# Routing weights transposed on TensorE and spread expert by expert, with a new written order for the first block

### Which function is being tuned?

```python
logits = x @ router_w                                  # 8 experts
probs = jax.nn.softmax(logits, axis=-1)
topk_w, topk_idx = jax.lax.top_k(probs, 2)
topk_w = topk_w / jnp.sum(topk_w, axis=-1, keepdims=True)
h = jax.nn.silu(einsum('td,edh->teh', x, w_gate)) * einsum('td,edh->teh', x, w_up)
y = jnp.einsum('teh,ehd->ted', h, w_down)
combine = zeros((T, 8)).at[arange(T)[:, None], topk_idx].add(topk_w)
routed = jnp.einsum('te,ted->td', combine, y)
shared = (silu(x @ sw_gate) * (x @ sw_up)) @ sw_down
return routed + shared
```

### What was edited?

The weights (tokens on partitions, 8 experts along the row) are transposed on TensorE, two transposes per unit, into 8 partitions of PSUM bank 5; ScalarE copies them to `combine_t`; the scratch now holds 8 rows of 256 tokens per unit, and `spread` has each expert's 256 weights side by side. The bank's other users get waits for that copy. The written order of the first block is new on every engine and its loop runs one round fewer, being cut at another place. The second block is untouched.

```diff
--- before.py
+++ after.py
@@ -97,7 +97,7 @@
     UT = 2
     UTOK = UT * P
     UNITS = BATCH * TILES // UT
-    FIRST, LAST = -2, BATCH + 3
+    FIRST, LAST = -2, BATCH + 2
 
     with Phase(nc) as ctx:
         gla = ExitStack()
@@ -121,7 +121,7 @@
         hs, hf = msb("hs", [P, 2, UTOK]), msb("hf", [P, 2, UTOK])
         h = [msb("h_hi", [P, 2, UTOK], F32R), msb("h_lo", [P, 2, UTOK], F32R)]
         acc = msb("acc", [P, UT, D])
-        spread = msb("spread", [P, UTOK, EXPERTS])
+        spread, combine_t = msb("spread", [P, EXPERTS, UTOK]), msb("combine_t", [EXPERTS, UTOK])
         mstats, mmv = msb("stats", [P, UT, 6]), msb("mv", [P, UT, 2])
         mvar, mrs, mnb = msb("var", [P, UT]), msb("rs", [P, UT]), msb("nb", [P, UT])
         router, r2 = msb("router", [P, DC, EXPERTS]), msb("r2", [P, DC, 2 * EXPERTS], F32R)
@@ -176,6 +176,7 @@
         LG = ps[:, 0, 0:UT * 2 * EXPERTS].rearrange("p (t e) -> p t e", t=UT)
         Y, PST = ps[:, 2, 0:D], ps[:, 2, 0:V]
         A, O, KT, T = ps[:, 3, :], ps[:, 4, 0:V], ps[:, 5, 0:QK], ps[:, 5, 0:V]
+        WT = ps[0:EXPERTS, 5, 0:UTOK].rearrange("e (t i) -> e t i", t=UT)
         MX = ps[:, 6, :].rearrange("p (c i) -> p c i", c=DC)
         LAST_UNITS = UNITS - UT
 
@@ -218,6 +219,7 @@
         in_later, later_split = (ctx.semaphore("later_w_" + n) for n in ("in", "hi"))
         in_router, r2_ready = ctx.semaphore("moe_in_router"), ctx.semaphore("moe_r2_ready")
         mx_ps, lg_ps, gu_ps, dn_ps = msig("mx_ps", 1), msig("lg_ps", 1), msig("gu_ps", PLANES), msig("dn_ps", PLANES)
+        wt_ps, wt_act = msig("wt_ps", 1), msig("wt_act", 1)
         mx_hi, lg_act, ratio_act = msig("mx_hi", 1), msig("lg_act", 1), msig("ratio_act", 1)
         hs_act, h_hi, y_act = msig("hs_act", PLANES), msig("h_hi", PLANES), msig("y_act", 1)
         mx_lo, hf_v, h_lo, acc_v = msig("mx_lo", 1), msig("hf_v", PLANES), msig("h_lo", PLANES), msig("acc_v", 1)
@@ -231,7 +233,7 @@
 
         def bank_of(engine, signal, b, n):
 
-            if 0 <= b < (UNITS if signal is lg_act else BATCH):
+            if 0 <= b < (UNITS if signal in (lg_act, wt_act) else BATCH):
                 engine.wait_ge(signal.sem, signal.at(b, n))
 
         block = ctx.enter_context(nc.Block())
@@ -251,12 +253,12 @@
 
             def unit_weights(u):
 
-                sp.wait_ge(comb_v.sem, comb_v.at(u, 1))
-                sp.dma_start(dram["kept"][u].rearrange("(t p) e -> p t e", p=P), combine[:, :, :]).then_inc(kept.sem, 16)
+                sp.wait_ge(wt_act.sem, wt_act.at(u, 1))
+                sp.dma_start(dram["kept"][u], combine_t[:, :]).then_inc(kept.sem, 16)
                 sp.wait_ge(kept.sem, kept.at(u, 16))
                 sp.wait_ge(hw_p.sem, hw_p.at(u, 0))
-                sp.dma_start(spread[:, :, :].rearrange("p i e -> p (i e)"),
-                             dram["kept"][u:u + 1].rearrange("o i e -> o (i e)").to_broadcast([P, UTOK * EXPERTS]))\
+                sp.dma_start(spread[:, :, :].rearrange("p e i -> p (e i)"),
+                             dram["kept"][u:u + 1].rearrange("o e i -> o (e i)").to_broadcast([P, UTOK * EXPERTS]))\
                   .then_inc(spread_in.sem, 16)
 
             prime(sp, in_x, kept, spread_in)
@@ -380,7 +382,7 @@
                 u = 2 * b + half
                 pool.wait_ge(hf_v.sem, hf_v.at(u, j + 1))
                 pool.wait_ge(spread_in.sem, spread_in.at(u, 16))
-                pool.tensor_tensor(hf[:, j % 2, :], hf[:, j % 2, :], spread[:, :, j - SHARED], ALU.mult).then_inc(hw_p.sem, 1)
+                pool.tensor_tensor(hf[:, j % 2, :], hf[:, j % 2, :], spread[:, j - SHARED, :], ALU.mult).then_inc(hw_p.sem, 1)
 
             def unit_norm(b, half):
                 if not runs(b):
...
@@ -596,6 +598,14 @@
                 act.wait_ge(weigh_step.sem, weigh_step.at(u, 0))
                 act.activation(ratio[:, :], gap[:, :], ACT.Exp).then_inc(ratio_act.sem, 1)
 
+            def unit_weights(b, half):
+                if not runs(b):
+                    return
+                u = 2 * b + half
+                act.wait_ge(wt_ps.sem, wt_ps.at(u, 1))
+                act.wait_ge(kept.sem, kept.at(u, 0))
+                act.activation(combine_t[:, :].rearrange("e (t i) -> e t i", t=UT), WT, ACT.Copy).then_inc(wt_act.sem, 1)
+
             def gate(b, half, j):
                 if not runs(b):
                     return
@@ -928,7 +940,7 @@
                         indexf[:, :, k:k + 1].to_broadcast([P, UT, EXPERTS]), ALU.is_equal))
                     chain.link(dve.tensor_tensor(picked[:, :, :], picked[:, :, :],
                                                  wt[:, k, :].unsqueeze(2).to_broadcast([P, UT, EXPERTS]), ALU.mult))
-                dve.wait_ge(kept.sem, kept.at(u, 0))
+                dve.wait_ge(wt_ps.sem, wt_ps.at(u, 0))
                 dve.tensor_tensor(combine[:, :, :], first[:, :, :], second[:, :, :], ALU.add).then_inc(comb_v.sem, 1)
                 chain.close()
 
@@ -975,100 +987,100 @@
...
+                masked(p, 3)
                 new_state(p, 2)
                 hidden(p - 1, 1, 7)
+                queries_hi(p + 1, 1)
+                keys_lo(p + 1)
+                unit_x_lo(p, 0)
+                hidden_lo(p - 1, 1, 6)
                 split_x(p + 2)
-                hidden_lo(p - 1, 1, 6)
-                unit_x_lo(p, 0)
-                keys_lo(p + 1)
-                queries_hi(p + 1, 1)
-                outputs_lo(p, 2)
-                hidden(p - 1, 1, 8)
                 hidden_lo(p - 1, 1, 7)
                 later_lo(p - 1, 0)
+                hidden(p - 1, 1, 8)
+                outputs_lo(p, 2)
+                gated(p, 3)
                 unit_route(p, 0)
-                gated(p, 3)
                 hidden(p - 1, 1, 9)
+                mean_squares(p, 3)
                 unit_combine(p, 0)
                 hidden_lo(p - 1, 1, 8)
                 later_lo(p - 1, 1)
                 hidden(p, 0, 0)
-                mean_squares(p, 3)
                 masked(p + 1, 0)
+                residual(p, 2)
                 hidden_lo(p - 1, 1, 9)
                 later_lo(p - 1, 2)
-                residual(p, 2)
+                queries_hi(p + 1, 2)
+                hidden(p, 0, 1)
+                outputs_lo(p, 3)
                 statistics(p, 2)
-                hidden(p, 0, 1)
...
@@ -1167,8 +1179,8 @@
                 if not runs(b):
                     return
                 pe.wait_ge(ogn_p.sem, ogn_p.at(b, t + 1))
-                bank_of(pe, *((kt_sb, b, 1), (kt_sb, b, 2), (kt_sb, b, 3), (kt_sb, b + 1, 1))[t])
-                bank_of(pe, *((ot_lo, b - 1, 4), (kt_sb, b, 2), (kt_sb, b, 3), (ot_lo, b, 3))[t])
+                bank_of(pe, *((kt_sb, b, 1), (wt_act, 2 * (b-1) + 1, 1), (kt_sb, b, 3), (wt_act, 2 * b + 0, 1))[t])
+                bank_of(pe, *((ot_lo, b - 1, 4), (kt_sb, b, 2), (kt_sb, b, 3), (wt_act, 2 * b + 0, 1))[t])
                 for c in range(V // P):
                     last = pe.transpose(T[:, c * P:(c + 1) * P], og_n[:, t % 2, c * P:(c + 1) * P], ident[:, :])
                 last.then_inc(t_ps.sem, 1)
@@ -1214,6 +1226,19 @@
                                          stop=(c == DC - 1), skip_group_check=True)
                 last.then_inc(lg_ps.sem, 1)
 
+            def unit_weights(b, half):
+
+                if not runs(b):
+                    return
+                u = 2 * b + half
+                pe.wait_ge(comb_v.sem, comb_v.at(u, 1))
+                pe.wait_ge(wt_act.sem, wt_act.at(u, 0))
+                bank_of(pe, *((kt_sb, b + 1, 1), (kt_sb, b + 1, 2))[half])
+                bank_of(pe, *((ot_lo, b, 3), (ot_lo, b, 4))[half])
+                for t in range(UT):
+                    last = pe.transpose(WT[:, t, :], combine[:, t, :], ident[:, :])
+                last.then_inc(wt_ps.sem, 1)
+
             def up(b, half, j):
                 if not runs(b):
                     return
@@ -1252,11 +1277,10 @@
...
                 unit_x(p, 0)
                 outputs(p, 3)
+                up(p - 1, 1, 8)
                 outputs_by_features(p, 2)
-                up(p - 1, 1, 8)
                 unit_logits(p, 0)
-                values_gates(p + 2, 0)
-                keys(p + 1, 0)
                 up(p - 1, 1, 9)
                 products(p + 1, 0)
+                project_gates(p + 2)
                 down(p - 1, 1, 6)
+                projected(p, 2)
+                keys(p + 1, 0)
                 up(p, 0, 0)
                 down(p - 1, 1, 7)
-                project_gates(p + 2)
-                projected(p, 2)
+                values_gates(p + 2, 0)
+                unit_weights(p, 0)
                 down(p - 1, 1, 8)
                 up(p, 0, 1)
-                down(p - 1, 1, 9)
                 outputs(p + 1, 0)
                 outputs_by_features(p, 3)
+                down(p - 1, 1, 9)
                 up(p, 0, 2)
...
@@ -2425,7 +2452,7 @@
                  "d_heads": keep("skip_heads", [P, dram["D"].shape[1], 2]), "a_log": keep("a_log", [P, heads]),
 ```

(175 more changed lines are left out.)

20 lines of the change are left out of this document (4 added, 16 removed).

### Where does the old version spend its time?

How to read it: one execution, slowest core, us unless ns; L and a number is a source line. 1 busy time by engine, 2 the same in 40 slices (tenths; PEclk the granted TensorE clock), 3 DMA queues, 4 the chain that set the end, 5 groups by cost and what they waited for, 6 DMA issues and landing times.

```text
span 718.5 us, 13103 instructions
## 1 busy us (share of the span) xinstructions
PE 626.6 (87%) x4328; PEld 561.5 (78%) x4328; DVE 490.8 (68%) x1074; ACT 449.8 (63%) x839; POOL 346.8 (48%) x387
## 2 busy tenths in 40 slices
PE   2677898999899999989247999999999999999984
PEld 1465787999798989988125688889988899989973
DVE  2378778776767776756366897676779777757642
ACT  2577476467636454555356986967787878785432
POOL 1377564635554645425193875543455546552111
PEclk9989899999999999999576999999999999999998
DMA  7500200110010010144000000000000000000000
GB/s 253 204 31 0 89 1 16 45 48 13 2 60 36 26 60 2 61 165 174 0 0 1 1 0 3 0 2 1 14 4 1 16 1 16 2 16 1 16 16 30
DMA packets 14786, 25.62 MB, mean 36 GB/s; under 512 B 6368, under 2 KB 11776, under 8 KB 13440
## 3 DMA queue, kind: packets, MB, share of 16 engines
q1 hardware_dynamic: 14720, 24.78, 9.8%
HBM read 22.62 MB, written 2.16 MB: 34 GB/s over the span
## 4 chain that ended last, share of the span: by engine, by line
PE 37%; DVE 7%; ACT 3%; issue 3%; POOL 0%; DMA 0%; ACTq 0%; POOLq 0%; DVEq 0%
PE ssd_ps L73 7%; PE ssd_ps L75 7%; PE ssd_ps L74 7%; PE ssd_ps L2324 6%; PE ssd_ps L2251 3%; DVE ssd_cv L1879 3%; PE ssd_ps L2262 1%; PE ssd_ps L2239 1%; PE ssd_ps L2230 1%; PE ssd_ps L2270 1%; PE ssd_ps L2196 1%; PE ssd_ps L2231 1%; PE ssd_ps L2146 1%; DVE ssd_m L1901 1%; PE ssd_ps L2220 0%
## 5 line engine op out<-in xcount | busy, mean ns | idle before, releaser
L383 POOL TENSOR_TENSOR moe_hf<-moe_hf,moe_spread 128x256 f32<-128x256 f32 x64 | 62.9, 986 | 99.2 <-DVE moe_hf L942 79.6
L73 PE MATMUL gla_ps<-x_hi,w_moe_hi 128*128 128x256 f32 x320 | 93.2, 291 | 3.6 <-issue 2.5
L75 PE MATMUL gla_ps<-x_hi,w_moe_lo 128*128 128x256 f32 x320 | 89.7, 280 | 0.0
L74 PE MATMUL gla_ps<-x_lo,w_moe_hi 128*128 128x256 f32 x320 | 89.4, 279 | 0.0
L605 ACT ACTIVATE moe_hs<-gla_ps 128x256 f32<-128x256 f32 x80 | 30.7, 384 | 79.7 <-PE gla_ps L75 79.4
L73 PE MATMUL ssd_ps<-mlp_x_hi,w_mlp_hi 128*128 128x256 f32 x256 | 74.0, 289 | 4.0 <-issue 3.2
L75 PE MATMUL ssd_ps<-mlp_x_hi,w_mlp_lo 128*128 128x256 f32 x256 | 71.7, 280 | 0.0
L74 PE MATMUL ssd_ps<-mlp_x_lo,w_mlp_hi 128*128 128x256 f32 x256 | 71.5, 279 | 0.0
L73 PEld LDWEIGHTS gla_ps<-x_hi,w_moe_hi 128*128 128x128 f32 x320 | 60.5, 189 | 8.1 <-issue 4.8
L942 DVE TENSOR_TENSOR moe_hf<-gla_ps,moe_hs 128x256 f32<-128x256 f32 x80 | 33.9, 423 | 40.1 <-ACT moe_hs L605 37.7
L74 PEld LDWEIGHTS gla_ps<-x_lo,w_moe_hi 128*128 128x128 f32 x320 | 60.4, 189 | 0.6
(11 more groups left out here) (292 smaller groups left out, 2142.1 us busy)
## 6 DMA issues: line engine op xcount, KB each, us to landing
moe_spread<-kept SPq DMA_DIRECT2D x8, 1024.0 KB, 4.7
w_moe_raw<-in_w_moe SPq DMA_DIRECT2D x4, 960.0 KB, 12.1
w_mlp_raw<-in_w_mlp SPq DMA_DIRECT2D x1, 3072.0 KB, 11.5
gla_xT<-in_xT SPq DMA_DIRECT2D x4, 512.0 KB, 3.9
x_tokens<-in_x SPq DMA_DIRECT2D x1, 2048.0 KB, 10.2
out_x<-mlp_acc SPq DMA_DIRECT2D x8, 256.0 KB, 2.1
w_ssd_raw<-in_w_ssd SPq DMA_DIRECT2D x1, 1288.0 KB, 6.2
w_ssd_out_raw<-in_w_ssd_out SPq DMA_DIRECT2D x1, 512.0 KB, 7.1
```

What stands on the lines that cost most here:

```text
L73: pe.matmul(out, a[0], b[0], start=start, stop=False)
L74: pe.matmul(out, a[0], b[1], start=False, stop=False)
L75: return pe.matmul(out, a[1], b[0], start=False, stop=stop)
L383: pool.tensor_tensor(hf[:, j % 2, :], hf[:, j % 2, :], spread[:, :, j - SHARED], ALU.mult).then_inc(hw_p.sem, 1)
```

### How fast was the old version?

| what | before |
|---|---|
| time, median of 3 runs (lowest to highest) | 718.6 us (718.38 to 719.78) |
| profiled execution: its own time, its span | 720.3 us, 718.5 us |
| mean granted TensorE clock | 0.951 |
| busy in the span: TensorE matmuls, weight loads | 626.6 us (87%), 561.5 us (78%) |
| busy in the span: VectorE, ScalarE, GpSimd | 490.8 us, 449.8 us, 346.8 us |
| TensorE busy from 54 to 100 us, clock | 36.85 of 46 us, 0.89 |
| TensorE busy from 100 to 340 us (stretches of 50, 50, 50, 50, 20, 20 us) | 47.33, 47.11, 47.95, 48.12, 17.75, 18.69 us |
| TensorE busy from 340 to 360 us (end of the first block), clock | 6.57 of 20 us, 0.52 |
| DMA of weights, issue to landing (median) | store of 8 KB 1.5 us, spread of 1024 KB 4.7 us |

### Did it help?

Run time went down by 0.82%.

The kernel after takes 713.32 us (median; 712.23 to 714.32) against 719.0 us before in the same comparison: ratio 0.9918, 95% interval 0.9900 to 0.9936. It is faster by about 0.8%, twice the 2.8 us that were forecast, and inside the range.

The account below looks back on a forecast made before the run. The prediction took TensorE to bound the first block, busy 227 of 240 us from 100 to 340 us. Gains of 5.0 us less 2.2 us for transposes made about 2.8 us faster: 715.8 us, range 709.5 to 721.5 us.

Parts of the forecast that it names:

- The weighted multiplication: First block, GpSimd: reading weights in rows cuts 986 ns toward 652 ns, shortening the down product's 3.2 us wait; 1.5 us gained.
- GpSimd was not the bound: First block: 21 us less GpSimd work over 64 planes can shrink only the down product's wait of 3.2 us.
- The price of the transposes: TensorE, first block: 16 transposes at 209 ns, some 3.3 us; idle gaps take a third, leaving 2.2 us lost.
- 2 of the 4.7 us: TensorE, first block: the new order shortens the unit's input transposes' 4.7 us wait for a plane; 2 us gained.
- 1.5 of the 4.6 us: At the start: splitting the unit first shortens the router products' 4.6 us wait for its low half; 1.5 us gained.
- The way to be slower: Transposes and ScalarE's copy land weights later; about 1 us more stall per unit over 8 units gives 724 us.

### Why was the prediction right, and where its sizes were not?

**The main cause is the new written order, and it alone.** With the new order and the old layout the kernel takes 713.09 us (0.9917 of before, 0.9897 to 0.9937), as fast as with the whole change (713.32 us, 0.9918). With the new layout in the old order it takes 718.69 us (0.9997, 0.9981 to 1.0014).

**The weighted multiplication.** The prediction said that contiguous weights cut it from 986 to about 652 ns, which shortens the wait of the down products and gains 1.5 us. It was cut to 770 ns, two thirds of that step. With the layout alone the down products' wait, 3.2 us before, is gone from TensorE's view of 100 to 340 us, so the mechanism fits and the credit of 1.5 us was low; but the time did not change, as the transposes, below, stood against it. That GpSimd was not the bound, as the prediction said, fits: with the layout alone these multiplications kept GpSimd busy 11 us less, and it idled 11.7 us more in front of them. The Trainium skill's "GPSIMD Engine Reference", section "Performance pitfalls for Q7 kernels", says that reading SBUF in steps over 8 bytes costs about half as much again per element. The trace agrees in direction only: with steps of 32 bytes the median was 932 ns, without them 737 ns, a factor of 1.26.

**The price of the transposes.** The prediction took 16 of them at 209 ns, 3.3 us, of which 2.2 us would show. They held TensorE 3.3 us. What it left out is that TensorE waits for what it is to transpose: 7.3 us in front of them, 3.2 of it at the first unit (2.2 us in all with the layout alone). Against that, under the new order, the down products wait 3.1 us where they wait 8.6 us with the old layout. In the time, layout and transposes together came to nothing that shows: 718.69 us with them alone, where the interval is 0.2% to either side, and 713.32 against 713.09 us in the new order. The forecast had them at 0.7 us of loss, which these runs can't tell from zero.

**The order was mis-sized.** The prediction counted 3.5 us for it: 2 of the 4.7 us in which a unit's input transposes waited for a plane, and 1.5 of the 4.6 us in which the first router product waited for the low half of the unit's input. The order alone brought 6 us (0.0083 of 719.47 us). Both waits fell by more than was credited, by 2.2 and 3.7 us. That this comes near the 6 us is no account of it, since others moved at the same time: under the new order alone the down products' wait rose from 3.2 to 8.6 us. The step that failed was to read an order's worth from two of its waits: a list of calls moves many waits at once, and a profile shows only those that the old order had.

**What makes such an order fast or slow.** An engine works through its list one call after the other, so a call whose input comes late holds up calls that are ready. When four calls of VectorE were put back, so that the low half of a plane stood again ahead of the split of a unit's input for the router (the unit's split) and of the keys' and queries' splits, the kernel took 719.83 us (1.0010, 0.9992 to 1.0027): the place of four calls in one list was enough to lose the whole gain. In a later round the trace shows VectorE idle for 1.97 us at the late call while the keys' and queries' splits, which were ready, stood behind it; the unit's split then came 1.0 us later behind the call ahead of them all, and TensorE waited up to 1.1 us at a time for it. That this idle time is what the later rounds lost is read from the trace; no run changed it alone. Against the kernel after, this run was 2.2 us ahead at the first unit's split, 1.9 us behind at the second's and 6.4 us behind at the eighth's, so about half of what it fell back came near the start.

**Near the start another cause stands beside it.** At about 70 us GpSimd splits a piece of the expert weights, and the VectorE call with two inputs in SBUF that starts behind it takes 3.6 to 5.3 us, where the medians of these calls are 0.5 to 1.9 us. In the kernel before it was the split of a later sequence, which stood ahead of the unit's split; in the kernel after it was a small addition in the routing (3.64 us); with the four calls put back it was the queries' split (4.73 us), and TensorE waited 4.75 us for the split behind it. In the three faster kernels (713.32, 713.09 and 711.67 us) the small addition met this piece, in the seven others a split of 128x512 elements or more. No run moved GpSimd's piece alone, so what part of the gain hangs on this meeting is open. Such a meeting need not cost time: with TensorE's first projection put back to its old place (711.67 us), a queries' split met an earlier piece and took 4.16 us, and that kernel was no slower. Nor is it all: with the split of the later sequence put back too (720.06 us), the lag behind the kernel after was 1.8 us at the second unit's split and grew to 5.7 us at the eighth's, and GpSimd's last piece had ended before 90 us.

**But no piece carries the gain alone.** VectorE's five calls in the new order, with all else as before, took 723.71 us (1.0056, 1.0036 to 1.0076), slower than before. There the queries' split stood first and was ready, but ran beside GpSimd's pieces twice and took 4.25 and 4.72 us in place of 0.68, and TensorE's waits for the splits behind it grew from 3.7 and 4.6 to 6.8 and 5.5 us. The new order in the first rounds only, or in all rounds but these, took 721.14 and 720.29 us. That TensorE's first projection came 4 us earlier had no part in the gain that shows: with it put back the kernel took 711.67 us (0.9904, 0.9866 to 0.9942). In the profiled runs the lead over the kernel before was 6.1 us at the second unit's split and 7.4 us at the end of the first block, but how the 6 us divide between the start and the later rounds was settled by no run.

**The way to be slower.** The prediction feared that weights landing later would stall each unit by 1 us, 724 us in all. With the layout alone the first spread was issued at 86.2 us instead of 82.4, and GpSimd's waits for the weights stayed at 19.1 us against 19.4; the kernel took 718.69 us, so no loss shows. Under the new order these waits were 8.2 us with the old layout and 11.9 us with the new one: there the layout did lengthen them by 3.7 us, without a loss that shows in the time.

### What carries over to other kernels?

Judge a change of layout and a new written order apart: run each alone before crediting either. In a list that an engine works through in order, look for idle time in front of a call while calls behind it are ready, and move those ahead; here the place of four calls decided over 0.9%, though part of it came from what another engine did at that time. A piece of an order that was worked out as a whole need not help in another order, and may cost: which calls are ready first, and which of them meet work of another engine that slows them, depends on the lists of the other engines.

### What did the runs show of the hardware?

Splits on VectorE were slowed by work that GpSimd did at the same time. In the kernel before, the 128x1024 split of a sequence took 5.25 us beside GpSimd's 4.42 us split of weights (start us, length us):

```profile
68.77 4.42 POOL L337 TENSOR_TENSOR w_moe_lo<-w_moe_raw,w_moe_hi 128x1920 fp32r<-128x1920 f32 x1
69.02 5.25 DVE L761 TENSOR_TENSOR x_lo<-gla_xT,x_hi 128x1024 fp32r<-128x1024 f32 x1
...
74.20 0.68 DVE L893 TENSOR_TENSOR x_lo<-gla_ps,x_hi 128x512 fp32r<-128x512 f32 x1
```

In the kernel after GpSimd's piece comes later and the same split takes 1.68 us; the price is then paid by a small addition of 128x16 elements, which takes 3.64 us:

```profile
70.32 0.68 DVE L905 TENSOR_TENSOR x_lo<-gla_ps,x_hi 128x512 fp32r<-128x512 f32 x1
70.92 1.68 DVE L773 TENSOR_TENSOR x_lo<-gla_xT,x_hi 128x1024 fp32r<-128x1024 f32 x1
...
71.49 5.31 POOL L339 TENSOR_TENSOR w_moe_lo<-w_moe_raw,w_moe_hi 128x1920 fp32r<-128x1920 f32 x1
...
73.19 3.64 DVE L915 TENSOR_TENSOR moe_lg<-moe_lg 128x16 f32<-128x16 f32 x1
```

Both slowed VectorE calls end within 1.1 us of the end of GpSimd's piece, at 73.19 and 76.80 us. With four calls put back, where a split met the piece, the same addition took 0.16 us. The Trainium skill's "SBUF — State Buffer", section "Who interferes with whom", says that a VectorE instruction with two SBUF inputs contends with a GpSimd instruction that reads SBUF, and that issue order decides which of two contending instructions blocks. The traces agree, since both calls have two such inputs and started second.
